# Row maxima of 32 queries by four heads over visible keys, early high passes, last normalisation in halves

### Which function is being tuned?

```python
x = x + attn(layernorm(x), wq, wk, wv, wo)      # causal, rotary positions, softmax over keys
h = layernorm(x)
gate, up = h @ Wg.T, h @ Wu.T                   # Wg, Wu [4096, 512], Wd [512, 4096]: code value * scale
inter = (tanh(0.79788 * (gate + 0.044715 * gate**3)) * gate * 0.5 + gate * 0.5) * up
x = x + inter @ Wd.T
```

### What was edited?

A piece of the scores by query had been one head's 128 queries by 512 keys, with a mask where the block holds the diagonal. Now a piece has 32 queries of each of the four heads, and its keys end where those queries stop seeing. The stacks of queries are stored in that order, so the copies that fill them and the products that read them by key take a permuted view, and the mask becomes the same for every piece. The high passes of the first two projections are issued apart, ahead of the low parts of the weights. The last tile's normalisation, its transposes and its split go in two halves, and the first gate product takes the low part of its input last. The first product's wait is for the high parts only; the bank that up is written to is chosen by what frees last. All slots of AT are set anew (71 of them as before), and AFTER_A goes from 26 to 23.

```diff
-        pieces = [(u, h, c) for u in range(UNITS) for h in range(REP) for c in range(unit(u)[0] + 1)]
+        pieces = []
+        for u in range(UNITS):
+            first = unit(u)[0] * BLOCKS
+            if first > 0:
+                pieces += [(u, False, ((b, 0, BANK, 0),)) for b in range(BLOCKS)]
+            pieces += [(u, True, ((3, first, 4 * P, 0),)), (u, True, ((2, first, 3 * P, 0),)),
+                       (u, True, ((1, first, 2 * P, 0), (0, first, P, 2 * P)))]
+        C_NORM = ((0, 0, KV_HEADS), (1, 0, 2), (1, 2, 4))
...
-                    act.activation(q_stack[2 * u], bank(qt_bank(2 * u)), ACT.Copy).then_inc(b_qt_sb[0], 1)
+                    act.activation(by_block(q_stack[2 * u]), by_head(bank(qt_bank(2 * u))), ACT.Copy).then_inc(b_qt_sb[0], 1)
...
-                u, h, c = pieces[n]
-                if h == 0 and c == 0:
+                u, diagonal, segments = pieces[n]
+                if n == first_piece(u):
                     wait(dve, b_max_parts, u - 3)
                 dve.wait_ge(b_by_query, n + 1)
+                for b, _, cols, at in segments:
+                    scores = bank(item_bank("piece", n), cols, at)
+                    maximum = maxima_of(u)[:, b:b + 1, 1 if diagonal and unit(u)[0] > 0 else 0]
+                    if diagonal:
+                        last = dve.tensor_tensor_reduce(scores, scores, mask_q[:, BANK - cols:], -1.0, -MASKED, ALU.add,
+                                                        ALU.min, maximum)
+                    else:
+                        last = dve.tensor_reduce(maximum, scores.unsqueeze(1), axis=AX_X, op=ALU.max, negate=True)
+                last.then_inc(b_part_max, 1)
...
+                for i in at("early", j):
+                    n = items_a[i][1]
+                    for a in range(2):
+                        pe.wait_ge((a_xt_hi, a_xt_lo)[a], n + 1)
+                        for c in range(DC):
+                            if a == 0:
+                                pe.wait_ge(w_hi_done[False], c + 1)
+                            pe.matmul(bank(proj_bank(i), 2 * KV), lhs_chunk((lhs_hi, lhs_lo)[a], n, c),
+                                      w_chunk(w_hi, False, c), start=a == 0 and c == 0, stop=False)
...
-                pe.matmul(dst, q_stack[u][:, h * P:(h + 1) * P],
-                          k_stack[:, g * T + c * BANK:g * T + (c + 1) * BANK], start=True, stop=True
-                          ).then_inc(b_by_query, 1)
+                for b, first, cols, at in segments:
+                    pe.wait_ge(a_kt_sb, first + cols // P)
+                    mm = pe.matmul(bank(item_bank("piece", n), cols, at),
+                                   q_stack[u][:, b * P:(b + 1) * P],
+                                   k_stack[:, g * T + first * P:g * T + first * P + cols], start=True, stop=True)
+                mm.then_inc(b_by_query, 1)
...
-                    mm = pe.matmul(dst.rearrange("p (h q) -> p h q", h=REP),
+                    mm = pe.matmul(dst.rearrange("p (h b q) -> p h b q", h=REP, q=STEP),
                                    k_stack[:, g * T + kb * P:g * T + (kb + 1) * P],
-                                   q_stack[u].rearrange("p (h q) -> p h q", h=REP)[:, :, skip:],
+                                   by_block(q_stack[u]).rearrange("p b h q -> p h b q")[:, :, skip // STEP:, :],
                                    start=True, stop=not diagonal)
...
-            pe.wait_ge(c_xt_lo, OWN_TILES)
+            pe.wait_ge(c_xt_hi, len(C_NORM))
+            pe.wait_ge(*last_use[GATE[0]])
...
+                passes = [(a, 0, c) for a in range(2) for c in chunks] + [(0, 1, c) for c in chunks]   # first gate and up
```

More of the change, by code:

```diff
@@ L45 @@
 STEP = P // SHARE
+BLOCKS = P // STEP
 VW, HALF_P = HD + 2, P // 2
@@ L56 @@
 GAP = 16
-AFTER_A = 26
+EARLY_ITEMS = 2
+AFTER_A = 23
 EARLY = ((0, 0), (0, 1), (1, 0), (1, 1), (0, 2))
 AT = {
[L60 to L96, removed]
[3 rows of a table removed]
-    "c_at": (62, 68, 69, 70),
-    "c_at_hi": (60, 64, 64, 67),
-    "c_at_lo": (67, 68, 68, 69),
-    "c_proj": (69, 70, 70, 70),
[L104 to L117, removed]
@@ new lines @@
+    "stats": (1, 1, 1, 1, 12, 21, 23, 26),
+    "deviation": (0, 0, 0, 0, 3, 10, 12, 16),
+    "xn": (1, 1, 3, 3, 7, 8, 10, 13),
+    "xt": (0, 0, 0, 0, 1, 2, 4, 5),
+    "xt_hi": (2, 3, 4, 4, 8, 10, 13, 22),
+    "xt_lo": (1, 2, 6, 7, 26, 29, 31, 36),
+    "early": (0, 0),
+    "projection": (0, 0, 0, 0, 0, 3, 4, 7, 8, 9),
+    "v": (5, 5, 7, 7, 11, 20, 25, 26),
+    "rope": (9, 11, 19, 26, 26, 30, 35, 37, 38, 44),
+    "rotated": (0, 0, 7, 11, 13, 22, 25, 26, 31, 34),
+    "k_hi": (7, 7, 9, 9, 23, 24, 27, 31),
@@ new lines @@
+    "k_lo": (7, 8, 12, 16, 26, 26, 30, 35),
+    "k_transposed": (2, 2, 4, 7, 9, 10, 13, 18),
+    "k_stacked": (10, 13, 17, 23, 29, 31, 32, 41),
+    "q_hi": (12, 20, 32, 32),
+    "q_lo": (17, 23, 35, 41),
+    "q_transposed": (4, 7, 19, 23),
+    "q_stacked_even": (21, 26, 33, 38),
+    "q_stacked_odd": (35, 43, 47, 49),
+    "w_kv_hi": (0, 1, 2, 2),
+    "w_q_hi": (4, 4, 4, 6),
+    "w_kv_lo": (3, 3, 3, 5),
+    "w_q_lo": (7, 7, 9, 15),
+    "piece": (7, 7, 8, 8, 10, 10, 13, 15, 17, 18, 23, 26, 26, 26, 28, 31, 31, 31, 32, 33, 33, 33, 36, 39, 40, 40,
+        41, 41, 43, 44, 46, 48, 49, 50, 50, 50, 50, 51, 53, 54),
@@ new lines @@
+    "row_max": (37, 37, 41, 43, 45, 45, 45, 45, 46, 46, 50, 50, 51, 51, 51, 51, 51, 51, 52, 56, 56, 56, 56, 56,
+        56, 56, 59, 59, 60, 60, 60, 60, 60, 60, 60, 62, 62, 62, 62, 62),
+    "max_parts": (31, 37, 37, 49, 52, 52, 60, 60),
+    "max_transposed": (9, 20, 20, 32, 35, 43, 53, 59),
+    "max_stacked": (30, 36, 37, 44, 47, 50, 53, 55),
+    "out_sb": (35, 41, 44, 47, 53, 54, 57, 58),
+    "out_ps": (32, 40, 53, 58, 58, 60, 68, 69),
+    "scaled": (55, 59, 63, 63, 63, 64, 64, 66),
+    "neg_max": (55, 58, 60, 62),
@@ new lines @@
+    "key": (12, 13, 16, 25, 25, 28, 29, 32, 32, 33, 34, 35, 40, 40, 41, 42, 43, 44, 45, 47, 49, 50, 51, 51, 53,
+        53, 54, 55, 58, 58, 59, 60, 60, 61, 61, 62, 64, 65, 65, 66),
+    "exp": (31, 32, 32, 39, 39, 40, 41, 43, 43, 44, 45, 45, 47, 47, 48, 48, 48, 50, 50, 50, 51, 51, 51, 51, 53,
[3 rows of a table added]
+    "c_at": (60, 68, 69, 70),
+    "c_at_hi": (56, 58, 59, 59),
+    "c_at_lo": (63, 67, 67, 68),
+    "c_proj": (69, 70, 70, 70),
+    "c_x": (67, 70),
+    "c_deviation": (66, 70),
+    "c_xn": (70, 70, 70),
@@ L118 @@
+    "c_xt": (70, 70, 70),
+    "c_xt_hi": (65, 65, 66),
+    "c_xt_lo": (70, 70, 70),
+    "c_kept": (65, 68),
+    "wo_hi": (25, 26, 32, 40),
+    "wo_lo": (28, 32, 47, 57),
+    "pack": (7, 25, 29, 61),
+    "unpack": (26, 34, 35, 36, 47, 61, 62, 63, 63, 63, 69, 69),
+    "w_full": (39, 56, 63, 63, 65),
+    "w_high": (50, 51, 58, 58, 62),
+    "w_low": (63, 65, 65, 65, 70),
 }
@@ L145, in block_kernel @@
         minus_half = sb("minus_half", 1)
-        neg_part = [sb(f"neg_part{r}", REP * OWN_TILES) for r in range(4)]
+        neg_part = [sb(f"neg_part{r}", BLOCKS * OWN_TILES) for r in range(4)]
         neg_max = [sb(f"neg_max{r}", REP) for r in range(4)]
@@ L347, in chunk_cols, with norm_parts @@
             return before + REP * (P - skip)
-        pieces = [(u, h, c) for u in range(UNITS) for h in range(REP) for c in range(unit(u)[0] + 1)]
+        pieces = []
[5 more added lines that the diff above has]
+                       (u, True, ((1, first, 2 * P, 0), (0, first, P, 2 * P)))]
         C_PARTS = ((0, 0, KV_HEADS), (1, 0, 2), (1, 2, 3), (1, 3, 4))
+        C_NORM = ((0, 0, KV_HEADS), (1, 0, 2), (1, 2, 4))
+        def norm_parts(t):
+            return [n for n, part in enumerate(C_NORM) if part[0] == t]
         def c_groups(n):
@@ L361, in last_piece, with by_block, by_head, first_piece @@
             return max(n for n, (v, _, _) in enumerate(pieces) if v == u)
+        def by_block(ap):
+            return ap.rearrange("p (b h q) -> p b h q", b=BLOCKS, q=STEP)
+        def by_head(ap):
+            return ap.rearrange("p (h b q) -> p b h q", b=BLOCKS, q=STEP)
+        def first_piece(u):
+            return min(n for n, (v, _, _) in enumerate(pieces) if v == u)
         def maxima_of(u):
-            return neg_part[u % 4][:].rearrange("p (h c) -> p h c", h=REP)
+            return neg_part[u % 4][:].rearrange("p (b c) -> p b c", b=BLOCKS)
+        def mask_by_max(n):
+            return pieces[n][1] and pieces[n][0] in MAX_MASKS
         items = []
@@ L374, in block_kernel @@
                       if C_PARTS[n][1] == 0]
-            items += [(s, "c_xt", t, (c_xt_lo, t + 1)) for t in at("c_xt", s)]
+            items += [(s, "c_xt", n, (c_xt_lo, n + 1)) for n in at("c_xt", s)]
         free_banks = [(1, (a_xt_lo, HALF)), (7, (a_kt_sb, HALF))]
@@ L395, in block_kernel, with xt_part, xt_scores, strided @@
         WARM_START, WARM_TILES, WARM_NORM, WARM_SPLIT = 17, (5, 6, 2), 14, 6
+        def xt_part(buf, n):
+            t, first, stop = C_NORM[n]
```

(87 more changed lines are left out.)

### What does the profiler show before the change?

The page is one execution under the profiler, slowest core; times in us unless marked ns, Lnnn a source line. Parts: engine busy times, 40 slices in busy tenths (PEclk is TensorE's granted clock), DMA queues, the critical chain, the costliest instruction groups (busy, mean ns, idle before and its releaser), DMA issues.

```text
span 261.0 us, 4627 instructions; the slowest of 8 cores (243.1 to 261.0 us)
## 1 busy us (share of the span) xinstructions
PE 253.3 (97%) x1634; PEld 212.5 (81%) x1634; DVE 194.0 (74%) x349; ACT 166.7 (64%) x252; POOL 172.2 (66%) x162
## 2 busy tenths in 40 slices
PE   8789999999999999999999999999999999999994
PEld 2479989677656666759999999999999999999983
DVE  3588787796677893577999769669888898863432
ACT  3676937666664477346886676677778877665320
POOL 7438634512127043543999989889999999999540
PEclk9998888888888888888888888889999999999999
DMA  7996930013000005005433551461365330000002
GB/s 171 308 306 180 279 123 3 0 43 120 0 3 0 1 3 162 0 3 161 139 86 108 152 150 47 128 163 48 114 163 152 85 116 12 4 0 3 0 0 80
DMA packets 7350, 23.59 MB, mean 90 GB/s; under 512 B 928, under 2 KB 1056, under 8 KB 7072
## 3 DMA queue, kind: packets, MB, share of 16 engines
q1 hardware_dynamic: 7328, 23.30, 30.8%
HBM read 22.77 MB, written 0.52 MB: 89 GB/s over the span
## 4 chain that ended last, share of the span: by engine, by line
PE 85%; DVE 4%; issue 3%; DMA 3%; POOL 2%; ACT 1%; POOLq 1%; SPq 0%; DVEq 0%
PE psum L956 42%; PE psum L1147 16%; PE psum L1058 8%; PE psum L1013 5%; PE psum L1033 5%; DMA x_keys<-in_x_keys 3%; PE psum L944 2%; PE psum L1002 2%; PE psum L1038 1%; PE psum L966 1%; POOL dn_lo L535 1%; PE psum L1084 1%; PE psum L1075 1%; PE psum L973 1%; POOLq L123 1%
## 5 line engine op out<-in xcount | busy, mean ns | idle before, releaser
L535 POOL TENSOR_TENSOR gu_lo<-w,gu_hi 128x1024 fp32r<-128x1024 f32 x32 | 76.8, 2419 | 20.1 <-ACT gu_hi L650 19.9
L956 PE MATMUL psum<-q_stacks,gu_hi 128*128 128x256 f32 x512 | 73.5, 289 | 0.0
L956 PEld LDWEIGHTS psum<-q_stacks,gu_hi 128*128 128x128 f32 x512 | 69.0, 202 | 1.7 <-DVE q_stacks L896 0.5
L650 ACT ACTIVATE gu_hi<-w 128x1024 fp32r<-128x1024 f32 x32 | 33.8, 1058 | 13.9 <-PE psum L956 7.7
L956 PE MATMUL psum<-q_stacks,gu_lo 128*128 128x256 f32 x256 | 42.0, 289 | 0.0
L535 POOL TENSOR_TENSOR dn_lo<-w,dn_hi 128x1024 fp32r<-128x1024 f32 x16 | 38.6, 2414 | 1.2 <-ACT dn_hi L650 1.2
L956 PEld LDWEIGHTS psum<-q_stacks,gu_lo 128*128 128x128 f32 x256 | 36.4, 202 | 0.0
L853 DVE TENSOR_TENSOR w<-values,psum 128x1024 f32<-128x1024 fp8e5 x28 | 33.9, 1212 | 0.5 <-ACT psum L644 0.5
L665 ACT ACTIVATE probs<-psum 128x512 f32<-128x512 f32 (+1 forms) x40 | 21.0, 549 | 14.2 <-PE psum L1033 5.8
L922 DVE SCALAR_TENSOR_TENSOR y_buf<-y_buf,psum 128x512 f32<-128x512 f32 x16 | 11.0, 687 | 24.7 <-ACT y_buf L711 24.7
L1147 PE MATMUL psum<-dn_hi,act_hi 128*128 128x512 f32 x64 | 26.1, 408 | 0.2 <-POOL act_lo L581 0.2
(11 more groups left out here) (116 smaller groups left out, 460.9 us busy)
## 6 DMA issues: line engine op xcount, KB each, us to landing
codes<-in_codes SPq DMA_DIRECT2D x16, 768.0 KB, 6.1
gu_s<-in_gu_scales SPq DMA_DIRECT2D x16, 256.0 KB, 3.1
x_keys<-in_x_keys SPq DMA_DIRECT2D x8, 256.0 KB, 9.2
w_raw<-in_wq SPq DMA_DIRECT2D x1, 1024.0 KB, 10.7
wo_raw<-in_wo SPq DMA_DIRECT2D x1, 1024.0 KB, 7.5
w_raw<-in_wkv SPq DMA_DIRECT2D x1, 512.0 KB, 6.6
x_own<-in_x_own SPq DMA_DIRECT2D x1, 512.0 KB, 10.0
out<-x_own SPq DMA_DIRECT2D x2, 256.0 KB, 2.0
```

The lines of the kernel that those rows point to most:

```text
L535: pool.tensor_tensor(low_part_of(q, m), weight_slot(q, m)[:], f32(high_part(q, m)), ALU.subtract).then_inc(w_lo_part, 1)
L650: act.activation(high_part(q, m), weight_slot(q, m)[:], ACT.Copy).then_inc(w_hi_part, 1)
L956: mm = pe.matmul(dst, lhs(a, c), rhs(b, c), start=k == 0 and c == 0, stop=k == len(passes) - 1 and c == DC - 1)
```

### What were the times without the change?

| | before |
|---|---|
| time, median of 3 runs | 263.06 us (262.97 to 263.21) |
| the profiled execution's own time | 262.86 us |
| its span, slowest core (core 6) | 261.0 us |
| spans of cores 0 to 3, granted clock | 243.1 to 243.5 us, 0.998 to 1.000 |
| spans of cores 4 to 7, granted clock | 260.4 to 261.0 us, 0.882 to 0.885 |
| TensorE (PE) busy on core 6 | 253.3 us, 97% |
| VectorE (DVE) busy | 194.0 us, 74% |
| GpSimd (POOL) busy | 172.2 us, 66% |
| ScalarE (ACT) busy | 166.7 us, 64% |
| share of PE in the chain that ended last | 85% |

### Faster or slower?

Faster: a run takes 7.6% less time than it did.

| | before | after |
|---|---|---|
| time, median of 6 runs in turn | 263.08 us (262.71 to 263.62) | 259.64 us (243.03 to 260.09) |
| ratio of the times compared, 95% interval | | 0.924 (0.922 to 0.926) |
| the profiled execution's own time, its span | 262.86, 261.0 us | 259.6, 257.8 us |
| PE busy | 253.3 us | 249.6 us |
| DVE busy | 194.0 us | 185.6 us |

The median fell by 3.4 us, 1.3%. The ratio of 0.924 says 7.6%, and can't be understood without one fact of the runs: it sets executions of the changed kernel in which no core was granted less than 0.99 of the clock (243.0 to 243.3 us, three of eight) against executions of the kernel before which all took 263 us, as the profiled one did with four cores at 0.885. The median of the changed kernel comes from executions with two such cores.

The account below looks back on a forecast made before the run. TensorE, always busy in attention at clock 0.81, was taken as the bound. Savings of 3.1, 0.9 and 0.2 us made 4.2, or 3.4 to 4.2 after the clock's give-back: 263.1 - 3.8 = 259.3 us, range 256.0 to 262.0.

Parts of the forecast that it names:

- if it rises at the same moment as before: TensorE's clock after 200 us: 1.00, its rise assumed at an unchanged time, so a fifth of the saving is lost.
- The columns: Scores by query in attention: 24,576 columns become 18,432, and the 6,144 dropped save 12 x 0.26 = 3.1 us of TensorE.
- The permuted reading of the queries: Scores by key in attention: the same number of columns read through a permuted view, priced at nothing.
- VectorE's shorter maxima: Row maxima of the scores in attention: less VectorE work, worth nothing at the end, since TensorE does not wait for them.
- The early passes: Before the first projection at 14.27 us: 16 products move into TensorE's idle time, counted as 0.9 us saved.
- The end of phase c: Wait of 0.50 us for the last low part, mostly covered by six filler products: counted as 0.2 us saved.
- The slots: Strongest way to slower: new order makes TensorE wait for banks or row maxima, some 5 us, ending at 264.2; slower 0.07.
- What is given back: Second layer: more of it runs at 0.81, losing a fifth of the 4.2 us saving, which leaves 3.4 to 4.2 us.

### Why the forecast time held and the measured ratio did not

The main cause of the time that was saved: TensorE's stream is the time of attention, and the scores by query lost a quarter of their columns. At full clock the second layer's first gate product starts 4.0 us earlier in the changed kernel, and 2.8 us of them are gone again when the dropped columns are put back as extra products. The main cause of the ratio of 0.924 is another: how many cores were held at 81% of the clock, which differs by chip and by execution.

**The step that failed** is the assumption under the sum, that TensorE's clock runs the same course after as before. It had been put as "if it rises at the same moment as before". In the executions that were forecast it did: with cores held at 0.81 from 18 to 178 us the change takes 263.1 to 259.6 us, beside 259.3 us forecast. But three of eight executions of the changed kernel had no such core and took 243.0 to 243.3 us, below the range of 256.0 to 262.0 us, while the kernel before had such cores in the execution that was profiled, and its six timed runs all lie at 262.7 to 263.6 us. The forecast had one course of the clock in its range and gave the other none, though the profile before showed four cores at 243 us beside four at 261. Run again on a chip on which no core is held, the changed kernel takes 242.8 us and the kernel before 246.4 us: ratio 0.985 (0.982 to 0.989). That the change made the low clock rarer isn't shown, and isn't ruled out. Three of eight against none of the seven before can be chance. But the five others of the changed kernel had two such cores each, where the one execution before whose cores are on record had four. The other two chips can't tell: on one no core was held at 0.81 in either kernel; on the other no core of the kernel before, or of the changed kernel with its first normalisations moved ahead, had a mean clock below 0.90, so neither had the low clock from 18 us on.

**The columns** (forecast: 6,144 columns less, worth twelve products of 512 at 0.26 us, 3.1 us at a clock of 0.81): held. With the columns put back as extra products the first gate product came 2.8 us later at full clock, where 12 steps of 0.233 us (twelve such products in phase c take 2.80 us) make 2.8. That these 3.1 us are also met at 0.81 is not shown by a run of its own; there four such products in a row still take 1.05 us. The Trainium skill, TensorE: Matmul & The Clock Gate, section Back-to-back issue gap, gives N/2.4 + 2.5 ns as the gap of an isolated product, about 216 ns at 512 columns, an estimate of 2.6 us for twelve, and about 131 ns for one in a sustained stream, an estimate of 1.6 us. The trace's 233 ns is 8% above the first and far above the second, and it decides.

**The permuted reading of the queries** (forecast: nothing): held. The 48 scores by key keep TensorE busy for 16.5 us before and 16.5 us after, on a core at full clock.

**VectorE's shorter maxima** (forecast: nothing at the end): not told apart from the slots. VectorE has 8.4 us less to do, and with the columns put back but the maxima short the gate still comes 1.2 us ahead of before (104.62 against 105.8 us), of which the halves of the last normalisation are 0.3 to 0.4. Some 0.8 us are thus of slots, early passes and shorter maxima together; which of them, no run here tells.

**The early passes** (forecast: 0.9 us): missed. They begin at 14.28 us where the first projection began at 14.27 us, since TensorE's order has them behind the transposes of the fourth tile, and the third and fourth tiles' rows are there only at 8.9 us, when VectorE takes up their statistics after 3.66 us of waiting. The first product behind the two projections starts at 17.90 us against 17.62 us before. With the first normalisations put back ahead of the weights' high part, which takes away a new wait of 2.3 us, the gate comes 0.15 us earlier and no more. No run leaves out the early passes alone.

**The end of phase c**, where the last normalisation goes in halves (forecast: 0.2 us): right at the low clock, from first filler to first gate product 6.4 us before and 6.2 us after; at full clock it is 0.3 to 0.4 us (with the normalisation whole again the gate comes 0.3 us later and the core ends 0.4 us later). There the twenty fillers are shorter, fourteen of them 3.04 us against 3.69 us at 0.81, and so cover less of the other engines' work.

**The slots** (forecast: priced only as the way to slower, new waits of 5 us): the other way round. The new pieces in the old slots bring 1.8 us of the 2.8 us that their columns are worth, with TensorE idle for 1.22 us between 30 and 96 us against 0.67 before; in the new slots it idles for 0.34 us. Slots, early passes and halves together are worth 2.2 us on top of the pieces in the old slots. So what the dropped columns are worth depends on the slots around them.

**What is given back** (forecast: up to a fifth): the gate starts 3.65 us earlier on core 6 (116.48 to 112.83 us), the span ends 3.2 us earlier, so 0.45 us, an eighth. The forecast took the loss in clock, 19%, for the loss in time. In the second layer a group of 60 products took 9.56 us at 0.81 and 8.27 us at full clock, so work moved to the low clock is done at 87% of the speed and not at 81%, and of 3.65 us this gives 0.5 us back.

So the sum was 4.2 us up to the gate where core 6 shows 3.65 us: 0.9 us too much for the early passes, some 0.35 us too little for the slots (what is left of 3.65 us behind 3.1 and 0.2 us). With a give-back that was put too high, these misses nearly cancel, and that 259.6 us came out beside 259.3 us is in part luck.

### What carries over to other kernels?

Where one engine is busy all the time, price a change by the columns that leave its stream and the steps of the chain (here 0.26 us at 0.81 of the clock, 0.233 us at full clock for 512 columns), not by busy sums: the 24 extra products of the columns put back show 7.4 us busy and cost 2.8 us; then ask whether the order of the work lets the engine move up. A product placed "early" is only early if nothing in its own engine's order ahead of it waits longer. And look at the spans and clocks of all cores before forecasting a ratio: if they fall into two groups, the forecast is of two times, and kernels are compared core by core at the same clock.

### What did the runs show of the hardware?

- A low clock that is neither 0.50 nor 1.00: 0.81 of 2.4 GHz, between the two levels. On the chip of the result it lasted from 18 to 178 us on four cores before and on two after, with TensorE busy all the time when it ended. On a second chip, in the four kept traces, it began at 110 to 118 us on all eight cores, 8 to 14 us behind the first gate product. One run there without a trace had four cores at 0.83, which takes the low clock through nearly the whole of it. On a third it did not come at all, in the kernel before and in the changed one. The Trainium skill, TensorE: Matmul & The Clock Gate, section Seeing it yourself, has a peak-current limiter that takes a whole die to 13/16 (81.2%) and holds it while the load lasts. The level agrees (0.81); that it takes a die whole and holds does not: cores 4 and 5 stayed at 1.000 and 0.997 beside cores 6 and 7 at 0.884, and it ended under full load. The measurement decides.
- The low clock costs less time than its number says. Twelve products of 512 columns took 3.15 us at 0.81 and 2.80 us at full clock (13% longer), 48 of 256 columns 6.41 and 5.47 us (17%), where 1/0.81 is 23%. A core that had 160 us of it took 18 us longer.
- A second kind of dip: 0.50 (1.2 GHz) between about 10 and 14 us, after TensorE had waited 2.65 us for the first tile. Cores whose mean clock of 0.993 tells of such a dip took about 2 us more (241.6 against 239.2 us in the changed kernel, 244.9 against 243.2 us before), and so the runs without a core at 0.81 differ by 2 us among themselves. Core 0 of the changed kernel, run again, TensorE's timeline and its clock:

```profile
10.62 1.09 PE L1023 MATMUL psum<-ident,xn 128*128 128x128 f32 x4 [2.65 <-ACT xn L667]
```
```profile
10.00:12.00 2.00, 1.38 (x6) 1.07 (x7) 1.64 (x4) 1.74 (x4) 0.80 (x3) 0.65 0.99 326
12.00:14.00 2.00, 2.00 (x7) 0.98 (x6) 0.69 (x1) 0.95 (x3) 1.31 (x4) 0.50 0.93 314
14.00:16.00 2.00, 1.91 (x12) 0.93 (x11) 0.91 (x2) 1.54 (x3) 0.00 (x0) 1.00 1.00 311
```

  Core 1 of the same execution waited 2.92 us and kept its full clock, so the wait alone does not decide it. Nor does it take that wait: with the new pieces in the old slots, where TensorE waits at most 0.65 us for the first tile, two cores fell to 0.50 at 14 us, after waits of 1.55 and 0.60 us (1.66 and 0.61 us on the other), and a third that had waited 2.16 and 0.61 us did not.
